# Token selection's logits on VectorE, the first cross attention's normalisation on GpSimd, and the first two attention stages interleaved

## The diff under test

Five edits:

1. **Constants.** VectorE and GpSimd no longer wait for the second part of the constants before stage A; VectorE waits in `a_kvm_`, GpSimd in `a_power_`, both at turn 0.
2. **A and B interleaved.** The fold of B's weights is cut in four pieces of two matmuls, one behind each of TensorE's last four iterations of A (`b_fold_`). ScalarE leaves the last three `a_final_` out of A's loop and runs them inside B's iterations 1 to 3, behind B's own work.
3. **Logits on VectorE.** `c_turn_`, its copy, the router product and the bias pass go. `c_lg_` multiplies X with the router vector (loaded spread over partitions by one more DMA) and sums along the row with the bias as start, in one VectorE instruction 256 wide. TensorE then turns that one column, broadcast, into bank 6 or 7 (`c_w_`, one transpose), and `c_cnt_` compares straight from PSUM, without the diagonal pick.
4. **Normalisation of B on GpSimd, a copy on ScalarE.** `b_final_` runs on GpSimd behind its powers; the copy of the turned probabilities (`b_pTc_`) moves from VectorE to ScalarE, where it stands first in the iteration.
5. **Fills.** `e_k_` and `e_v_` start at drain turn 10 instead of 12, one half to a turn.

```diff
@@ TensorE
-            def c_turn_(t):
-                wait(pe, normed.again(B_), t, 1)
-                wait(pe, c_xt, t, 1, back=1)
...
-                transposes(bank[6], lambda k: X[:, t.b, k * P:(k + 1) * P], KC, P).then_inc(c_tp.sem, 1)
             def c_w_(t):
-                wait(pe, c_xt, t, 1)
-                wait(pe, c_wc, t, 1, back=1)
...
-                product(bank[7][:, 0:P], [c_rw[:, k, :] for k in range(KC)],
-                        [c_xT[t.p][:, k, :] for k in range(KC)]).then_inc(c_wp.sem, 1)
+                wait(pe, c_lg, t, 1)
+                wait(pe, c_cnt, t, 3, back=2)
...
+                pe.transpose(bank[6 + t.p][:, 0:P], c_counts[:, t.b, 0:1].to_broadcast([P, P]), ident)\
+                  .then_inc(c_wp.sem, 1)
+            def b_fold_(i):
+                part = i - B
+                if part < 0:
+                    return
+                if part == 0:
+                    pe.wait_ge(l_bw, 64)
+                    wait_end(pe, a_qkb)
+                if part == KC:
+                    wait_end(pe, a_vb)
...
-            chained(pe, [[(b_pT_, 3), (b_s_, 2), (c_turn_, 6), (b_turn_, 0), (b_q_, 1), (c_w_, 7), (b_v_, 2),
+            chained(pe, [[(b_pT_, 3), (b_s_, 2), (c_w_, 7), (b_turn_, 0), (b_q_, 1), (b_v_, 2),
                           (b_y_, 3), (e_drain_, 7)]])
@@ ScalarE
-            pipelined(act, [(a_final_, 8), (a_osq_, 5), (a_fTc_, 3), (a_sq_, 1), (a_relu_, 2), (a_atc_, 4)])
+            pipelined(act, [(a_final_, 8), (a_osq_, 5), (a_fTc_, 3), (a_sq_, 1), (a_relu_, 2), (a_atc_, 4)], left=A_LEFT)
...
+            def a_rest_(i):
+                if 0 < i <= A_LEFT:
+                    a_final_(turn(B - 1 - A_LEFT + i))
+
+            chained(act, [[(b_pTc_, 3), (copy_xT(B_, None, b_qp), 0), (b_exp_, 2), (b_qc_, 1), (b_vc_, 2),
+                           (e_drain_, 7)]], a_rest_)
@@ VectorE
-            dve.wait_ge(l_const, 16)
...
+            def c_lg_(t):
...
+                wait(dve, normed.again(B_), t, 1)
+                dve.tensor_tensor_reduce(c_cmp[t.p][:, 0:KC, :].rearrange("p k d -> p (k d)"), X[:, t.b, 0:D], c_rw,
+                                         1.0, row("router_b"), ALU.mult, ALU.add, c_counts[:, t.b, 0:1])\
+                   .then_inc(c_lg.sem, 1)
...
-            chained(dve, [[(ln_final(B_), 5), (b_pTc_, 3), (b_max_, 2), (b_y_, 4), (c_cnt_, 8)]])
+            chained(dve, [[(b_rs_, 3), (b_max_, 2), (c_lg_, 6), (b_y_, 4), (c_cnt_, 8)]])
@@ GpSimd
+            def b_final_(t):
+                if t.b == 0:
+                    wait_end(pool, normed)
+                wait(pool, rstd.again(A_), t, 2)
+                pool.tensor_scalar(X[:, t.b, 0:D], y[t.p][:], mv[t.p][:, 0:1], lr[t.p][:, 1:2],
+                                   ALU.subtract, ALU.mult).then_inc(normed.again(B_).sem, 1)
+
+            chained(pool, [[(ln_power(B_), 0), (b_final_, 0)]])
```

134 lines of the change are left out of this document (62 added, 72 removed).

## What the kernel has to compute

```
x = _layernorm(x + _L0_attn_ref(x, ...))                    # stage A: linear attention, rmsnorms, rope, relu
x = _layernorm(x + _L0_xattn_ref(x, ctx_1024, ctx_1024, ...))  # stage B: causal cross attention, one head of 256
x = _layernorm(x + _L0_ffn_ref(x, ...))                     # stage C: starts with token selection
...
def _L0_xattn_ref(q, k, v, Wq, Wk, Wv, Wproj):
    att = einsum('bqd,bkd->bqk', q @ Wq.T, k @ Wk.T) * 16 ** -0.5
    att = softmax(where(causal, att, -inf))
    return einsum('bqk,bkd->bqd', att, v @ Wv.T) @ Wproj.T
...
def _L0_ffn_ref(x, ...):
    weights = (x @ router_w)[..., 0] + router_b[0]          # one logit for each token
    topv, topi = top_k(weights, 16)                         # of the 128 tokens of each sequence
    ...                                                     # the 15 kept ones go through a small transformer block
```

## Where the time went without the edit

| what | value |
|---|---|
| three timed runs | 892.79, 896.17, 896.87 us, median 896.17 |
| the profiled execution | 893.42 us, of which the span of the profile is 891.6 |
| mean granted TensorE clock | 0.982 of full speed |
| busy share of the span | TensorE 91%, VectorE 61%, ScalarE 57%, GpSimd 51% |
| stage A, by its rows | up to about 115 us |
| stage B with token selection's counts | about 117 to 186 us |
| gather of the kept tokens starts | 188.5 us |

### Profiler output for the unedited kernel

One profiled execution on the slowest core, in us unless ns is written; L12 is line 12 of the kernel. 1 busy time (PEld: TensorE's weight loads), 2 busy tenths in 40 slices (PEclk: granted clock), 3 DMA queues, 4 the chain that ended last, 5 costly groups with the idle time before them and its releaser, 6 DMA issues.

```text
span 891.6 us, 21329 instructions
## 1 busy us (share of the span) xinstructions
PE 812.5 (91%) x6466; PEld 663.1 (74%) x6467; DVE 543.2 (61%) x1608; ACT 509.6 (57%) x1348; POOL 457.4 (51%) x609
## 2 busy tenths in 40 slices
PE   5989679998898999998999987999889999999995
PEld 2666569875687788877677765555889999999963
DVE  3788727857413788888877899586233333333325
ACT  2556445544524888888888866310555565556524
POOL 4988511201306465544456542777766555555545
PEclk9999989999799999999999999999999999999998
DMA  9620011000007999994611001637576555655556
GB/s 308 203 69 12 13 42 43 25 25 13 13 21 244 316 279 336 298 295 139 249 38 35 8 33 37 243 136 251 168 109 104 94 93 96 97 92 93 97 75 250
DMA packets 86645, 113.52 MB, mean 127 GB/s; under 512 B 8224, under 2 KB 77600, under 8 KB 86048
## 3 DMA queue, kind: packets, MB, share of 16 engines
q1 hardware_dynamic: 71392, 90.49, 33.7%
q0 software_dynamic: 14448, 19.34, 13.4%
q10 hardware_dynamic: 720, 2.63, 0.8%
HBM read 48.40 MB, written 64.05 MB: 126 GB/s over the span
## 4 chain that ended last, share of the span: by engine, by line
PE 57%; DVE 12%; POOL 11%; ACT 8%; issue 8%; DMA 4%; SPq 0%; DVEq 0%; ACTq 0%; POOLq 0%
PE bank L1044 39%; POOL grid L948 7%; PE bank L1520 4%; ACT arena L1871 4%; PE bank L1057 3%; PE bank L1493 3%; PE bank L1530 1%; DMA const<-in_const 1%; PE bank L1388 1%; ACT arena L1882 1%; POOL arena L894 1%; DMA arena<-ys 1%; DMA ys<-arena 1%; DVE arena L2416 1%; DVE arena L2006 1%
## 5 line engine op out<-in xcount | busy, mean ns | idle before, releaser
L1044 PE MATMUL bank<-arena 128*128 128x256 f32 (+6 forms) x1028 | 276.6, 403 | 13.8 <-ACT arena L1669 8.7
L1044 PEld LDWEIGHTS bank<-arena 128*128 128x128 f32 (+1 forms) x1028 | 175.5, 190 | 71.4 <-issue 38.1
L1004 POOL DMA_INDIRECT ys<-arena x79 | 123.1, 1558 | 95.1 <-DVE arena L2535 74.5
L1044 PEld LDWEIGHTS bank<-arena,rows 128*128 128x128 f32 x1264 | 153.5, 192 | 8.6 <-ACT arena L1910 3.2
L1044 PE MATMUL bank<-arena,rows 128*128 128x128 f32 x1264 | 155.8, 276 | 2.5 <-ACT arena L1910 2.5
L1871 ACT ACTIVATE arena<-bank,arena 128x128 f32<-128x128 f32 x384 | 114.0, 420 | 5.7 <-DVE arena L2416 5.6
L1920 ACT COPY rows<-arena 128x1024 f32 x79 | 82.6, 1045 | 33.3 <-issue 24.4
L2524 DVE TENSOR_TENSOR arena<-arena,bank 128x256 f32<-128x256 f32 x79 | 33.3, 422 | 106.1 <-ACT arena L1905 105.6
L853 POOL TENSOR_TENSOR lr<-mv,const 128x1 f32<-128x1 f32 x48 | 9.1, 191 | 171.8 <-DVE mv L1957 171.8
L1882 ACT COPY arena<-bank 128x512 f32<-128x512 f32 x128 | 79.8, 624 | 21.1 <-PE bank L1520 20.2
L1520 PE MATMUL bank<-const,arena 128*128 128x128 f32 x512 | 80.5, 280 | 12.4 <-ACT arena L1882 9.6
(11 more groups left out here) (291 smaller groups left out, 1455.2 us busy)
## 6 DMA issues: line engine op xcount, KB each, us to landing
grid<-arena SPq DMA_DIRECT2D x1, 37264.0 KB, 133.9
arena<-in_f_w SPq DMA_DIRECT2D x18, 768.0 KB, 6.8
arena<-grid SPq DMA_DIRECT2D x79, 137.0 KB, 2.6
arena<-ys SPq DMA_DIRECT2D x8, 512.0 KB, 7.8
inT<-in_ctxT SPq DMA_DIRECT2D x30, 128.0 KB, 2.0
X<-in_x SPq DMA_DIRECT2D x1, 2048.0 KB, 15.7
arena<-in_c_w SPq DMA_DIRECT2D x2, 1024.0 KB, 5.4
ys<-arena SPq DMA_DIRECT2D x1, 2048.0 KB, 10.3
```

Source lines behind the costliest of these rows:

```text
L1004: pool.indirect_dma_start(ys, bass.IndirectOffsetOnAxis(ap=number, axis=0), s_y[t.ring(YR)], None, compute_op=ALU.add).then_inc(l_sy[t.rin ...
L1044: m = pe.matmul(o, lhs[k], rhs[k], start=k == 0, stop=k == n - 1)
```

## On the chip

The kernel now needs 1.5% less time.

Four runs of the changed kernel gave a median of 883.4 us (880.44 to 883.69), four of the kernel before beside them 896.4 (892.79 to 896.87); the ratio is 0.9851, with a 95% interval from 0.982 to 0.9881. The forecast was 880.0, with a range from 875 to 888.

What follows compares the result with a forecast made beforehand. In B TensorE was taken to set the 3.63 us turn, VectorE right behind at 3.29; VectorE sets the tail. Terms −2.1 −12.2 −0.6 = −14.9 gave 878.5 from 893.42 or 881.3 from 896.17; forecast 880, range 875 to 888.

Steps and rivals of the forecast that it cites:

- Start: Before A: VectorE's first add and GpSimd's rope product no longer wait for unread constants; −2.1 us, bounds 0 and −2.1.
- A to B: Hand-over: fold pieces push A by 2.6 us, VectorE sets B's first maximum; gives 6.2 us, bounds −3 and −7.
- A turn of B: Middle of B: TensorE's turn falls from 3.63 to 3.07 us; last maximum −12.2 with the hand-over inside, start apart.
- VectorE's turn: In B: VectorE's work falls from 3.29 to 2.87 us with a 0.44 logit, under TensorE's 3.07, cover 0.2.
- Tail: From B's last maximum to the gather: VectorE's work changes by −0.6 us; fills moved ahead cost nothing.
- The sum: Start, last maximum of B and tail together: −2.1 −12.2 −0.6 = −14.9 us.
- Behind the gather: Stages after the gather: taken as relative to it, with their only large transfers issued from it too.
- in full: Turn of B: logit waits for all of GpSimd's instruction, VectorE's turn 4.10, net −2.5, about 892 us; 7%.
- the row of 307.44: Evidence cited: VectorE's instruction beside GpSimd's tensor-scalar, started 0.75 after it, took its usual 0.43; so no logit delay.
- The first rival: Turn of B: logit waits for GpSimd's first part only, up to 0.75; net −8, 885 to 888 us; 12%.
- The half hand-over: A to B: gives less than half, through a late `a_final_` or TensorE losing clock when idle; 884 us; 7%.
- near 4.7: Turn of B: VectorE's turn must reach 4.7 us to make the kernel 0.5% slower, 900 us; 5%.

Runs made afterwards that it cites:

- e1_const_only: The kernel before with only the waits for the constants moved to their first readers; 893.53 us, ratio 0.9974 to the kernel before.
- e8_two_input: The changed kernel with an added, unread GpSimd product of y with itself (256 wide) ahead of B's normalisation each turn; 885.03 us, ratio 0.988.
- e2_no_interleave: The changed kernel with the fold behind A's last iteration again and all of A's normalisations ahead of B's copies; 888.25 us, ratio 0.9914.
- e9_left_two: The changed kernel with two of A's normalisations left behind on ScalarE instead of three; 884.18 us, ratio 0.9878.
- e3_turn_later: The changed kernel with the transpose of the logits two places later in TensorE's turn of B; 881.73 us, ratio 0.9839.
- e6_final_on_vector: The changed kernel with B's normalisation back on VectorE, GpSimd keeping only its power; 883.79 us, ratio 0.9868.
- the second execution: The changed kernel run again with no edit, beside the other kernels on one chip; 880.86 us, ratio 0.9826.
- e10_wide_two_input: The changed kernel with an added, unread two-input GpSimd product, 384 wide, in each turn of B; 887.10 us, ratio 0.9895.

## Afterwards

### Why the prediction was right, point by point

**Start: right.** Forecast −2.1, measured 12.23 to 10.13, and nothing took it back (e1_const_only, 2.0 there).

**A to B: right in mechanism, and nearly in size.** The pieces do push A's chain, and VectorE, behind `a_final_` of turn 13, does set the first maximum. Forecast 6.2 from the last square to it, measured 5.93. The last square was to be near 108 and came at 109.00, with a low stretch of the clock that took 1.9; without one it stands at 107.10 (e8_two_input), and the pieces push it by 2.3 from 104.83 (e1_const_only), where 2.6 was forecast. So the hand-over was forecast at 5.3 at the first maximum; the first pair of executions shows 4.5 (6.6 less the start's 2.1), and e2_no_interleave against e8_two_input, neither with a low stretch in A, 5.7. The forecast named only ScalarE's queue as what makes `a_final_` late. e9_left_two shows that GpSimd's power stands there as well, one microsecond sooner.

**A turn of B: TensorE's price right, a wait left out.** 3.07 is what the queue costs, as e3_turn_later shows with each turn at 3.07 or 3.08. The changed kernel had 3.16 in the mean of its last ten turns, since `c_w_` waits for the counts of two turns before. I had counted six records out and one in and not asked what the new transpose waits for. Over B that is 1.1 us. What the logit on VectorE and the copy on ScalarE win one by one, no run shows: from e1_const_only to e2_no_interleave B goes from 51.20 to 46.41 by all edits of its turn together, and of these only the normalisation (0.55) was run alone. The last maximum was forecast at −12.2 − 2.1 = −14.3 and moved by −12.6.

**VectorE's turn: right in outcome.** Forecast 2.87 and 0.2 idle; the logit was 0.44 in the forecast and is 0.48 in the record, 0.40 by distance. The idle time is 0.34 and 0.49, so that its own work is 2.74 in the turns of 3.08 and 3.23 that end with these waits. What I had not weighed is how little the move to GpSimd does in the turn (0.04 a turn, e6_final_on_vector).

**Tail: too small by half.** Forecast −0.6, measured 14.89 to 13.66, −1.2, at the one-hot. The three normalisations were the term that was too small: 1.0 less 0.2 of waiting for GpSimd, where e6_final_on_vector shows 1.65. Of the 1.2, 0.4 goes again at the gather, since the fill of the fourth context waits for its load, with TensorE's queue behind it:

```profile
173.28 1.13 PE L1049 MATMUL bank<-inT,arena 128*128 128x128 f32 x8 [1.63 <-DMA inT<-in_ctxT]
174.24 1.03 PE L1049 MATMUL bank<-arena,inT 128*128 128x256 f32 x4
175.11 0.38 PE L1232 MATMUL bank<-arena 128*128 128x120 f32 x2
```

"Ending as the gather starts, they cost nothing" failed by these 0.4 us; in the second execution that wait is 1.33 and the gather starts at 174.78, so that it is 0.1.

**The sum** was −14.9 at the gather; measured is −13.4. The 1.1 of the turns is the largest part of the difference, the low stretch in A the next. There is luck in how close the sum comes: the low stretch in the changed kernel's A took 1.9, those in A of the kernel before went with 0.6, and neither has a term in it.

**Behind the gather** the forecast kept everything constant. In the work it is; in single executions it isn't. From the one-hot to the expert loop took 436.4 to 437.3 us in the six profiled executions in which the clock stayed up between 192 and 204, and 438.5 to 440.3 in the eight in which it fell there. The expert loop took 227.1 to 227.6 in the eight in which its low stretch came between 612 and 632, and 228.5 to 231.5 in the six in which one came between 636 and 656 (e10_wide_two_input had one in both places and has the 231.5). The kernel before had neither loss, the first execution of the changed kernel both: from the one-hot to the loop 2.3 more than before (0.4 of it the fill's wait), in the loop 1.0, and behind its last copy 0.4. Without the 0.4 before the gather these are the 3.4 us. Its second execution had neither; behind the last copy it took 41.2 us, against 39.3 before, where both end in a low stretch. Why it falls in one execution and not in the next, no run shows.

**The rivals.** In the changed kernel the logit waited for GpSimd neither in full nor in part: 0.48 in each turn, beside 1.22. But the reason given in the forecast, that the row of 307.44 has the same form and its usual 0.43, is not why. That row begins 0.75 behind GpSimd's start, and the hold is over after about 0.34. The first rival's mechanism, a wait for GpSimd's first part, exists; its price was too high (up to 0.75), and the logit came 0.39 or later. That it did was not worked out in the forecast and is luck. An estimate from these rows: at its full 0.34 a turn, with 0.34 to 0.49 of VectorE's turn idle, the hold would have cost little.

The Trainium skill, "SBUF — State Buffer", section "SBUF: two separate sides", has the lock for the whole of an instruction, for any GpSimd instruction that reads SBUF. Of the products the runs show nearly that (0.42 of 0.61, 0.62 of 0.83; the row at 47.70 gives 0.64 of 0.84 by the same subtraction), of the one-input normalisation only its first 0.34 of 1.22. The half hand-over fell too, 8.2 us being gone between the last square and the first maximum, against 2.3 to 2.4 that the pieces push A. VectorE's turn never came near 4.7.

### What to carry to other kernels

When a piece of work moves into another engine's loop, ask of its own instruction which waits it brings: here one transpose in place of two transposes and two matmuls was cheaper by exactly its records, and lost 0.1 us a turn to a buffer that was read too late; two places later in the same queue it lost nothing. Work that fills in should stand ahead of the instruction that waits, not behind it: four pieces moved by one place won 2.1 to 2.3 us. An instruction moved off an engine is worth most where that engine sets the pace (2.2 us here, 1.65 of them in the tail), and a normalisation that waits on a third engine must not stand ahead of the copies that start the next stage.

### What the runs showed of the hardware

- A GpSimd instruction that starts first holds VectorE's two-input logit in the three forms seen that are 256 or 384 elements wide, but for different parts of its time: products of two inputs until 0.42 of 0.61 and 0.62 of 0.83 us (e8_two_input, e10_wide_two_input), a one-input normalisation until 0.34 of 1.22 (0.65, 0.60, 0.53 and 0.51 in place of 0.48 when the logit starts 0.17, 0.22, 0.30 and 0.31 behind it, six turns of six runs). From 0.39 on nothing is held. In the other direction the normalisation grows from 1.22 to between 1.26 and 1.51 when it starts while the logit runs.
- After the same 2.5 us of idle time, with the same program, TensorE's granted clock fell to the lower level in one execution (0.58 over 196 to 199) and stayed up in the other. The two take 439.08 and 436.63 us between the same two milestones; the difference is more than most of the edits here are worth. A low stretch in A (0.69 over 96 to 100) took 1.9 us ahead of B in the same way. So neither the end nor a single milestone decides, but distances between milestones in executions that have no low stretch between them.
